# Expert gates as rows of features, attention masks ahead of their projections, and four transpose slots in a small vision tower

## What was changed

In the experts the gates are split into three bf16 parts, turned to rows, and spread to 128 feature rows by a matmul (`gate_rows`); `down1` makes features by tokens for a pair at once, VectorE adds the bias and multiplies by the gate row, pairs are summed two by two, and eight matmuls turn them back to tokens. The ranks of the router are taken from the logits ahead of the Exp, and the Exp comes after the second Gelu group. In the first attention the mask is added ahead of the scores instead of multiplied in after the sigmoid. In the 4-head attentions the masks are issued earlier, the values of layer three's after the scores, `wide` has four slots, and all four heads are transposed ahead of the outputs. Counts of `stay_busy` change.

```diff
-        wide, ranks = views(region_c, (2, 512), (2, Q * NE * NE))
+        _, ranks = views(region_c, (2, 512), (2, Q * NE * NE))
+        wide = sb("wide", [P, 4, 512])
+        SCORE_BANKS = {"a2": (1, 2, 7, 6), "a3": (0, 1, 2, 7)}
+        GATE_BANKS = (3, 5, 6, 7)
 # ScalarE
             gelu1(0)
+            gelu1(1)
             table_for(ACT.Exp)
             evac(small[:, 0, ...], small[:, 1, ...], "r1_shifted", 1, "r1_exp", ACT.Exp)
             table_for(ACT.Gelu)
+            for i in range(2, NE // 2):
+                gelu1(i)
             for i in range(1, NE // 2):
-                gelu1(i)
-            evac(gates_t[:, :], bank[3][0:NE, :], "g1_tr", 1, "g1t_ready")
+                evac(gate_row[:, i, :], bank[GATE_BANKS[i]][:, :], "f1_gate_mm", i + 1, "f1_rows_by_act")
 # VectorE
-            dve.wait_ge(sem("sig_ready"), 1)
-            dve.tensor_tensor(att0[:, :, :], att0[:, :, :], bc(same_tok[:, :], 1, Q), ALU.mult)\
-                .then_inc(sem("att0_ready"), 1)
 # spread
-                if n >= 2:
-                    dve.wait_ge(sem(f"{name}_tr"), n - 1)
+                if n >= 4:
+                    dve.wait_ge(sem(f"{name}_tr"), n - 3)
 # experts on VectorE: combine() for each of 8 experts goes, and
+            split_gates("r1", 0)
+            def gated1(i):
+                dve.wait_ge(sem("f1_down"), i + 1)
+                ...
+                dve.scalar_tensor_tensor(out=features1[:, i, :], in0=bank[i % 3][:, :],
+                                         scalar=cols128[:, COL_B2 + i:COL_B2 + i + 1], in1=gate_row[:, i, :],
+                                         op0=ALU.add, op1=ALU.mult).then_inc(sem("f1_gated"), 1)
+            dve.tensor_copy(gate_row[:, 0, :], bank[GATE_BANKS[0]][:, :]).then_inc(sem("f1_row_by_dve"), 1)
+            for i in range(NE // 2):
+                gated1(i)
+                if i >= 2:
+                    a_pair, b_pair = (0, 1) if i == 2 else (2, 3)
+                    ...
+                    dve.tensor_tensor(features1[:, a_pair, :], features1[:, a_pair, :], features1[:, b_pair, :], ALU.add)
+            link(dve.tensor_tensor(hs[4][:, :, :], hs[3][:, :, :], tiles(4), ALU.add))
 # TensorE, first attention
-            stay_busy(0, 2)
+            stay_busy(0, 1)
+            pe.matmul(bank[4][:, :], ident_b[:, :], bc(other_b[:, :], 1, 4), start=True, stop=False)
...
-            stay_busy(0, 5)
-            pe.wait_ge(sem("att0_ready"), 1)
+            stay_busy(0, 3)
+            pe.wait_ge(sem("sig_ready"), 1)
 # TensorE, experts
+            def down1(i):
+                pe.wait_ge(sem("f1_ht"), 4 * i + 4)
+                ...
+                for c in range(2):
+                    for s in range(2):
+                        last = pe.matmul(bank[i % 3][s * D:(s + 1) * D, :], f1_w2[:, 2 * i + s, c, :],
+                                         hidden1[i % 2][:, s, c, :], start=(c == 0), stop=(c == 1))
+            def gate_rows(i):
+                ...
+                if i:
+                    pe.wait_ge(sem("f1_ht"), 4 * (NE // 2))
+                pe.matmul(bank[GATE_BANKS[i]][:, :], pair_rows[:, i, :], parts_t[:, :], start=True, stop=True)
             up1(0)
             stay_busy(0, 2)
+            up1(1)
+            down1(0)
+            up1(2)
+            down1(1)
+            turn_gates("r1")
+            up1(3)
+            gate_rows(0)
+            down1(2)
+            gate_rows(1)
+            gate_rows(2)
+            gate_rows(3)
+            down1(3)
+            for n in range(2):
+                pe.wait_ge(sem("f1_pairs_summed"), n + 1)
+                for q in range(Q):
+                    last = pe.matmul(tiles(4)[:, q, :], features1[:, 2 * n, tok(q)], two_i[:, :], ...)
 # TensorE, attention of layer three
-            stay_busy(3, 12)
+            stay_busy(3, 11)
+            other_images(6)
+            pe.wait_ge(sem("pos_bd_ready"), 4)
+            other_images(7)
             to_features(inner, 2, "x5n_ready", "x5n_tr")
-            stay_busy(3, 3)
+            other_images(1)
+            stay_busy(3, 2)
...
+            other_images(2)
             pe.wait_ge(sem("qk2_ready"), 1)
 # attention4 on TensorE
-                for h in range(HEADS4):
-                    other_images(1 + h)
...
+                if name == "a2":
+                    for q in range(Q):
+                        last = pe.matmul(bank[5][:, tok(q)], xt[5][:, tok(q)], wt[:, 3, :], start=True, stop=True)
+                    last.then_inc(sem("qk2_mm"), 1)
                 pe.wait_ge(sem(values), 1)
-                stay_busy(5, 17)
+                stay_busy(3, 20 if name == "a3" else 16)
...
-                for h in range(3):
+                for h in range(HEADS4):
                     turned(h)
                 outputs4((0, 1))
-                turned(3)
                 outputs4((2, 3))
 # TensorE, attention of layer four
-            stay_busy(1, 8)
+            stay_busy(0, 5)
+            for b in (0, 1, 2):
+                other_images(b)
+            pe.wait_ge(sem("v3_ready"), 1)
+            other_images(7)
             pe.wait_ge(sem("q3_ready"), 1)
             attention4("a3", 1, None, 1, "k3_ready", 1, "v3_ready")
```

More of the change, by code:

```diff
@@ L45 @@
 COL_V = COL_K + 4
-COL_END = COL_V + 4
+COL_B2 = COL_V + 4
+COL_END = COL_B2 + NE // 2
 def shape_constants():
@@ L92, in vit_tower @@
             "features_by_dve": ("x5nt_ready", "x8nt_ready", "x9nt_ready"),
+            "marks_by_dve": ("pair_rows_ready", "f1_bias_ready", "r1_gates", "r1_parts", "r1_parts_t", "f1_row_by_dve",
+                             "r3_gates"),
             "variance": ("x1_var", "x2_var", "x3_var", "x4_var", "x5_var", "x6_var", "f7_var", "c7_var",
@@ L151, in vit_tower @@
         x3_twice, ln3_twice = x4_twice, inner_twice
+        features1, gate_row = views(region_b, (NE // 2, T), (NE // 2, T))
         _, att4, qk4, v4 = views(region_b, (4, T), (4, T), (4, T), (Q, P))
@@ L186, in vit_tower @@
         f1_bias = sb("f1_bias", [P, 2 * NE])
-        f1_b2 = sb("f1_b2", [NE, D])
         wnat = sb("wnat", [D, 8, D])
@@ L236, in vit_tower @@
         bits = sb("bits", [P, 2, 3])
+        wide = sb("wide", [P, 4, 512])
         gates = sb("gates", [P, 2, Q, NE])
-        gates_t = sb("gates_t", [NE, T])
+        gate_parts = sb("gate_parts", [P, Q, 3, NE], BF16)
+        gate_rest = sb("gate_rest", [P, Q, NE])
+        parts_t = sb("parts_t", [3 * NE, T], BF16)
+        pair_rows = sb("pair_rows", [3 * NE, NE // 2, P], BF16)
         yacc = sb("yacc", [P, Q, D])
-        ytmp = sb("ytmp", [P, 2, Q, D])
         posadd = sb("posadd", [P, Q * HEADS4, SEQ])
@@ L311, in _ @@
                 load("rows_in", rows128[col:col + 4, :], a[f"L1_attn_b{n}"].rearrange("(c k) -> c k", c=4))
+            load("rows_in", rows128[COL_B2:COL_END, :], a["L1_ffn_b2"].rearrange("(k s) d -> k (s d)", s=2))
             load("rows_in", rows128[COL_LN + 3:COL_LN + 4, D:P], a["L3_ffn_ln2_w"].unsqueeze(0))
@@ L320, in _ @@
             load("l1_in", f1_wr[D:D + 1, :], a["L1_ffn_br"].unsqueeze(0))
-            load("l1_in", f1_b2[:, :], a["L1_ffn_b2"])
             for s in range(2):
@@ L438, in _ @@
             centre(hs[7], "x8")
-            pool.wait_ge(sem("r3_gates"), 1)
+            pool.wait_ge(*nth("r3_gates"))
             for i in range(NE // 2):
@@ L578, in gelu1 @@
                         if i >= 2:
-                            act.wait_ge(sem("f1_down"), 2 * i - 3 + half)
+                            act.wait_ge(sem("f1_down"), i - 1)
                         evac(hidden1[i % 2][:, half, c, :], bank[4 + 2 * half + c][:, :], "f1_up",
@@ L582, in gelu1 @@
                              bias=f1_bias[:, 4 * i + 2 * half + c:4 * i + 2 * half + c + 1])
-            act.wait_ge(sem("f1_bias_ready"), 1)
+            act.wait_ge(*nth("f1_bias_ready"))
             gelu1(0)
+            gelu1(1)
             table_for(ACT.Exp)
@@ L606, in _ @@
             evac(qk4[:, 2, :], bank[5][:, :], "qk2_mm", 3, "qk2_ready")
-            evac(v4[:, :, :], tiles(6, P), "qk2_mm", 4, "v2_ready")
+            evac(v4[:, :, :], tiles(5, P), "qk2_mm", 4, "v2_ready")
             def attention4(name):
@@ L800, in _ @@
                 dve.tensor_copy(two_i[rows, :], ident[rows, rows]).then_inc(sem("two_i_ready"), 1)
+            parts = slice(0, 3 * NE)
+            link(dve.reduce_sum(gate_rest[parts, 0, :], ident[parts, parts].rearrange("p (s e) -> p e s", s=3), axis=X))
+            dve.tensor_copy(pair_rows[:, :, :].rearrange("p k (s d) -> p (k s) d", s=2),
+                            bc(gate_rest[parts, 0, :], 2, D)).then_inc(sem("pair_rows_ready"), 1)
+            dve.wait_ge(*nth("pair_rows_ready"))
             dve.wait_ge(*nth("same_lt_ready"))
@@ L887, in spread @@
             def spread(n, name):
-                if n >= 2:
-                    dve.wait_ge(sem(f"{name}_tr"), n - 1)
-                dve.tensor_tensor(wide[:, n % 2, :].rearrange("p (k g j) -> p k g j", k=4, g=GRP),
+                if n >= 4:
```

(107 more changed lines are left out.)

## What the kernel has to compute

```python
def _L0_attn_ref(input, q_weight):
    query = jnp.einsum('bnd,de->bne', input, q_weight)
    att = jax.nn.sigmoid(jnp.einsum('bnd,bmd->bnm', query, input))
    return jnp.einsum('bnm,bmd->bnd', att, input)

def _L1_ffn_ref(x, Wr, br, ln_g, ln_b, W1, b1, W2, b2):      # 8 experts, two per token
    probs = jax.nn.softmax(xt @ Wr + br, axis=-1)
    top_p, top_idx = jax.lax.top_k(probs, 2)
    weights = top_p / top_p.sum(axis=-1, keepdims=True)
    xn = (xt - mu) * jax.lax.rsqrt(var + 1e-05)
    xe = xn[None, :, :] * ln_g[:, None, :] + ln_b[:, None, :]
    h = jax.nn.gelu(jnp.einsum('end,edh->enh', xe, W1) + b1[:, None, :], approximate=False)
    y = jnp.einsum('enh,ehd->end', h, W2) + b2[:, None, :]
    sel = jnp.take_along_axis(jnp.transpose(y, (1, 0, 2)), top_idx[:, :, None], axis=1)
    return (weights[:, :, None] * sel).sum(axis=1)

def _L2_attn_ref(...):                                       # 4 heads, with position scores
    attn = jax.nn.softmax((qk_score + pos_score) / math.sqrt(hd), axis=-1)
    return (attn @ v) @ Wo.T + bo

def _L3_ffn_ref(...):                                        # attention, then 8 gated experts
    att = jax.nn.softmax(jnp.where(causal, scores, -1e30), axis=-1)
    x = x + (att @ v) @ wo.T
    ...
h = h + _L0_attn_ref(_layernorm(h), L0_attn_q_weight)
...
h = h + _L1_ffn_ref(_layernorm(h), ...)
h = h + _L2_attn_ref(_layernorm(h), ...)
```

## The kernel as it stood

| what | before |
|---|---|
| median of 3 runs | 296.15 us (294.21 to 296.21) |
| the profiled execution: its time / span of the core | 294.81 us / 293.3 us |
| mean granted TensorE clock | 0.981 |
| PE busy | 270.5 us (92%) |
| DVE busy | 134.6 us (46%) |
| ACT busy | 113.8 us (39%) |
| chain that ended last | PE 69%, DVE 18%, ACT 5%, DMA 3% |

### Profiler output for the unedited kernel

The page is one execution under the profiler, slowest core; times in us unless marked ns, Lnnn a source line. Parts: engine busy times, 40 slices in busy tenths (PEclk is TensorE's granted clock), DMA queues, the critical chain, the costliest instruction groups (busy, mean ns, idle before and its releaser), DMA issues.

```text
span 293.3 us, 4038 instructions
## 1 busy us (share of the span) xinstructions
PE 270.5 (92%) x1519; PEld 152.8 (52%) x1519; DVE 134.6 (46%) x402; ACT 113.8 (39%) x215; POOL 21.0 (7%) x44
## 2 busy tenths in 40 slices
PE   5998899989999999968979999999999999699995
PEld 2663575447757884645454444454465544443322
DVE  6226546586327353744681111113180766555442
ACT  4265563446569424155531111111046010537500
POOL 8004000000000000000000000000030000002300
PEclk9999995999999988999999999999999999999999
DMA  7933069999200000000000000000000000000000
GB/s 146 182 93 86 13 139 197 156 164 152 39 0 0 3 2 0 0 0 2 0 0 0 0 0 2 0 0 0 2 1 1 0 2 0 0 2 0 0 1 18
DMA packets 31903, 10.30 MB, mean 35 GB/s; under 512 B 30443, under 2 KB 31566, under 8 KB 31886
## 3 DMA queue, kind: packets, MB, share of 16 engines
q1 hardware_dynamic: 31534, 9.59, 21.6%
q10 hardware_dynamic: 352, 0.48, 0.7%
HBM read 9.93 MB, written 0.13 MB: 34 GB/s over the span
## 4 chain that ended last, share of the span: by engine, by line
PE 69%; DVE 18%; ACT 5%; DMA 3%; issue 2%; SPq 1%; DVEq 0%; ACTq 0%
PE bank L1566 19%; PE bank L1196 5%; PE bank L1429 5%; DMA region_a<-in_x_dram 3%; PE bank L1675 3%; PE bank L1677 3%; PE bank L1439 3%; PE bank L1557 2%; DVE comp L861 2%; DVE region_c L891 2%; PE bank L1345 1%; SPq L286 1%; PE bank L1509 1%; PE bank L1315 1%; PE bank L1374 1%
## 5 line engine op out<-in xcount | busy, mean ns | idle before, releaser
L1196 PE MATMUL bank<-other_b,ident_b 128*128 128x512 bf16 x256 | 66.9, 409 | 4.5 <-POOL other_b L400 3.3
L452 ACT ACTIVATE region_b<-bank 128x512 f32<-128x512 f32 (+3 forms) x50 | 27.7, 570 | 72.3 <-PE bank L1557 48.5
L1566 PE MATMUL bank<-w2s,region_b 128*128 128x512 f32 (+1 forms) x120 | 54.0, 592 | 0.0
L1196 PEld LDWEIGHTS bank<-other_b,ident_b 128*128 128x128 bf16 x256 | 25.7, 106 | 35.9 <-issue 9.8
L1566 PEld LDWEIGHTS bank<-w2s,region_b 128*128 128x128 f32 x120 | 21.6, 190 | 21.5 <-issue 21.5
L1057 DVE TENSOR_TENSOR region_b<-x,upath 128x512 f32<-128x512 f32 x17 | 11.7, 691 | 38.7 <-PE bank L1557 38.3
L464 ACT ACT_TABLE_LOAD x21 | 26.9, 1283 | 1.8 <-PEq L1740 1.4
L452 ACT ACTIVATE region_a<-bank 128x512 f32<-128x512 f32 (+2 forms) x22 | 12.3, 599 | 10.8 <-DVE region_a L1028 2.9
L419 POOL TENSOR_TENSOR xc<-mv,h 128x256 f32<-128x256 f32 x8 | 4.9, 615 | 138.4 <-DVE var L731 134.8
L1557 PEld LDWEIGHTS bank<-ident,region_b 128*128 128x128 f32 x68 | 8.3, 141 | 9.5 <-issue 7.4
L861 DVE TENSOR_REDUCE comp<-bank 128x32 f32<-128x512 f32 x16 | 10.1, 683 | 5.4 <-PE bank L1490 3.0
(11 more groups left out here) (316 smaller groups left out, 379.4 us busy)
## 6 DMA issues: line engine op xcount, KB each, us to landing
w2s<-in_L_ffn_w2s_dram SPq DMA_DIRECT2D x2, 2032.0 KB, 23.6
region_a<-in_x_dram SPq DMA_DIRECT2D x4, 448.0 KB, 8.8
f_w<-in_L_ffn_W_dram SPq DMA_DIRECT2D x4, 256.0 KB, 6.1
w_nat<-in_L_ffn_w_dram SPq DMA_DIRECT2D x2, 256.0 KB
region_c<-in_L_tok_weight_dram ACTq DMA_DIRECT2D x1, 400.0 KB, 4.7
w2e_nat<-in_L_ffn_w_dram SPq DMA_DIRECT2D x1, 340.0 KB
padded<-in_L_attn_Wv_dram SPq DMA_DIRECT2D x2, 128.0 KB
w_end<-in_L_ffn_w_dram SPq DMA_DIRECT2D x2, 84.0 KB
```

Source lines behind the costliest of these rows:

```text
L452: return act.activation(dst, src, func, **kw).then_inc(sem(done), 1)
L1196: pe.matmul(bank[b][:, :], ident_b[:, :], bc(other_b[:, :], 1, 4), start=True, stop=True)
L1566: last = pe.matmul(bank[4 + q][:, :], z_t[:, s, tok(q)], weights, start=first, stop=final, skip_group_check=True)
```

## Measured

Change in run time: -3.2%.

The changed kernel takes 285.66 us (median of 4 runs, 285.45 to 285.78); the kernel before took 295.19 us beside it (4 runs). The ratio is 0.9676, 95% interval 0.963 to 0.9722: 3.2% faster. The prediction was 288.2 us with a range of 285.5 to 292.5, so the time lies in it, 0.16 us above its lower end.

What follows compares the result with a forecast made beforehand. One long chain across engines, mostly TensorE, was taken to bound the kernel. Gains of 5.1 + 1.6 + 1.1 + 0.7 = 8.5 us from 296.15 gave 287.7, put at 288.2 us for some wait; range 285.5 to 292.5.

Steps and rivals of the forecast that it cites:

- the experts: Gelu experts: paired 512-column down projections save some 1.8 us a pair on TensorE; 5.1 us reach the residual add.
- the two 4-head attentions: Layers three and four: masks and the fourth head's transposes leave the chain, about 1.1 us and 1.6 us won.
- The term that was too large: End of the experts: residual add near 103.7 us instead of 108.77, a gain of 5.1 us.
- The pace of ScalarE: Experts: ScalarE sets the pace with four Gelu groups, table loads, probe and Exp; last Gelu ends near 98 us.
- The term that was too small: 4-head attentions: with four slots the fourth head's transposes (0.60 us) no longer sit behind the first outputs.
- the masks: 4-head attentions: four masks (1.02 us) leave the path between keys and scores in the last; they hide less in the earlier.
- The masked multiply that left the first attention: First attention: it loses one masked multiply, 0.7 us.
- The shorter gate computation of the last router: Last router: gains nothing, because up projections that need no gates fill TensorE there.
- The strongest other side: Experts: TensorE idles, its clock falls to half through next attention and tree, ending near 298 us; slower had chance 0.04.

## Looking back

### Why the prediction was right, and which terms were off

The kernel became 3.2% faster (285.66 us against 295.19), 9.06 us by the two traces, where the forecast was 288.2 us from a sum of 8.5, counted from 296.15 us. Counted from 295.19 us the same sum gives 286.7. The mechanism of each large term was right. That the sum came so near is partly luck: the experts brought 0.95 us less than forecast, the two 4-head attentions 0.89 more (3.59 against 2.7), and 0.63 us came where the forecast had nothing.

**The main cause, the experts.** They won 4.15 of the 9.06 us, about 0.16 of it where the granted clock fell at the end of this stretch in the kernel before. The forecast said that down projections with the two experts of a pair in the two halves of the output rows cost half, and that 5.1 us of this come through to the residual add. The first part is shown: a pair takes 1.87 us instead of 3.71, and with both experts written to the same half, and nearly all else equal, it took 3.58 us and the kernel 291.05 us. With each wide matmul cut into four of 128 columns a pair stayed at 1.90 us and the kernel at 285.61. So in the new shape it is the two halves running at once that pays, and neither longer matmuls nor fewer weight loads do. With the old experts put back the kernel took 289.83 us, 4.2 us more. Why the old shape cost 3.71 us is not shown. It moved half as many columns in all as the run with one half (32 passes of 64 against 8 of 512), so columns do not set its price; its weight loads, 128 columns wide, filled 3.65 us of a pair, and those of the run with cut matmuls, as many but 64 wide, 1.73 us.

The Trainium skill has this as a rule: "TensorEngine Tiling (Array Packing)", section "When to Use Tiling", advises swapping the operands and using two column tiles where the moving dimension is 64; its section "Theoretical Speedup" gives up to twice the speed for a dimension of at most 64. This case agrees: 3.58 us in one half against 1.87 us in two is 1.91 times.

**The term that was too large.** Of the 5.1 us expected there, 4.15 came. The forecast let three gate rows and the last down pair (1.9 us) follow the last Gelu, then one gating, one sum and the way back to tokens. These items add up to 5.0 us, which from its 98 us gives 103.0 and not the 103.7 that it wrote; measured, it is 6.55 us from the last Gelu (96.73 us) to the residual add (103.28 us). In the chain after the change the end goes elsewhere: the last gate rows are issued by 97.59 us, ScalarE copies one (0.61 us), and VectorE then has five passes of 512 columns in a row (98.69 to 102.09 us, three gatings and two sums) before the tokens can come back. The last down pair ran beside it. The pace of ScalarE was right: the last Gelu was put at 98 us in the time of the kernel before, and it ended at 96.73 with the stretch starting 1.34 earlier.

**What the forecast left out there.** Moving the Exp and its table loads behind the second group of Gelu is a part of the gain: with it behind the first, the stretch of the experts took 22.48 us instead of 20.84. In the kernel before, with the Exp behind the first group, TensorE was on the chain throughout that time; the shorter down projections no longer fill it.

**The term that was too small.** For the two 4-head attentions 0.60 us each was put down to the fourth head's transposes leaving the place behind the first outputs. The chain won 1.23 and 1.21 us, because TensorE had also waited 0.61 us there for ScalarE's copy of those transposes, a step the forecast did not follow. With the transposes put back the two stretches grew by 1.14 and 1.13 us, so it is the order that brings the gain. With four slots and the old order the stretches were 0.08 us shorter than before in each attention, so the slots alone account for no more than 0.2 us.

**The terms that held, and one that did not.** In layer four's attention the masks won 0.99 us (1.0 forecast); there they stand behind the projections and not ahead of them, while VectorE works on the keys. In layer three's they won 0.16 us between the experts and the first spread, where the forecast's 1.1 us for this attention, less 0.60 for the transposes, leave 0.5 for them: the position terms end at 115.45 us and the scores are read from 115.47 on, as foreseen, and 0.27 us went to a new wait: a mask ahead of the transposes of the normed tokens waits for ScalarE's copies of the position weights, so the transposes begin 4.54 us after the residual add instead of 4.27. That wait is worth more than 0.27 us: the normed tokens were there 1.17 us ahead of the transposes, and the 0.91 us of the kernel before were twelve fillers that took 3.84 us while the granted clock was 0.67. The masked multiply that left the first attention gave 0.73 us (0.7). The shorter gate computation of the last router gave nothing: both chains lose or win 0.00 us from layer four's residual add on. These terms were read from the traces and not run alone.

**What stays open.** 0.63 us were won between the first attention and the experts. About 0.3 of it lies in the 8-head attention, whose spreads also have four slots now; no run took that apart, and the clock moves this part of the kernel by more than that (below). Why the old down projections cost 3.71 us a pair stays open too.

**The strongest other side** was that fewer fillers and idle gaps would drop TensorE's clock after the experts. TensorE did get less to do there (2.82 to 3.25 us busy in each 4 us from 99 to 111 us), and the granted clock was 1.00 throughout, where the kernel before had 0.80 from 107 to 109 us and 0.67 from 109 to 113 us. TensorE had been busy all the time from 83.7 to 108.8 us there. What made it fall there no run tells: with the old experts put back TensorE was busy through the same 25 us, and the clock stayed at 1.00 until 113 us.

### What to carry to other kernels

Pair matmuls with 64 output rows so that neighbours write different halves: here a pair of experts took 1.87 us in two halves and 3.58 us in one. Where the moving side is only 64 wide, swapping the operands makes such pairs (3.71 us before). When that makes TensorE faster, look again at what it used to cover (here two table loads on ScalarE worth 1.6 us, and a tail of VectorE passes) and move it to where something else still runs. Put transposes of all heads ahead of the first outputs, and count the copy behind each of them: here the transposes (0.60 us) and the copy (0.61 us) were both on the chain.

### What the runs showed of the hardware that was not expected

Two halves run side by side even when the program issues both matmuls of one half and then both of the other: a pair took 1.87 us in either order, and 3.58 us with one half only. Whether the pairing is done by TensorE or ahead of it no run tells. "TensorE: Matmul & The Clock Gate" in the Trainium skill, section "Architectural detail: the array is 16× 32×32, not 1× 128×128", says that TensorE's queue can pull weight loads ahead of running matmuls; the runs fit that and do not show it.

In a stretch whose code is the same in the changed kernel and in every kernel made from it, the granted clock from 40 to 50 us was 0.66 in the changed kernel, 0.83 with both experts written to one half, and 1.00 with the Exp behind the first Gelu group (0.67 in the kernel before), a mixture of 2.4 and 1.2 GHz in the lower ones. At 1.00 the chain reached the turning of layer two's normed tokens 1.9 us earlier than at 0.66 (46.02 against 47.94 us). So times of single runs can differ here by more than some of the effects, and stretches of the chain were compared instead.
